# Reading the input already transposed, in 512-token chunks, in a Nyström-attention and int8-FFN kernel

### What does this kernel compute?

```python
# x: (8, 2048, 512) f32; 16 heads of 32; 64 landmarks, each the mean of 32 tokens
qkv = x @ Wqkv + bqkv                      # q, k, v -> heads; q *= 1/sqrt(32)
q_l, k_l = mean of 32 tokens of q, of k
attn1 = softmax(q @ k_l.T); attn2 = softmax(q_l @ k_l.T); attn3 = softmax(q_l @ k.T)
out = attn1 @ (pinv6(attn2) @ (attn3 @ v)) # six Newton-like steps for the inverse
x = layernorm(x + out @ Wout + bout)
# FFN: rows of x and columns of rhs rounded to int8, int32 product, scaled back
x = layernorm(x + ffn(x, rhs))
```

### What was edited?

The kernel is given x a second time, as an input of shape (8, 512, 2048) with the tokens along the last dimension (`x_turned`, arranged on the host ahead of the launch). The transposes on TensorE go. x is brought in by 4 chunks of 512 tokens (1024 KB) into a buffer `XR1` of its own with two slots, that phase 2 overlays; ACT and DVE split and sum it from SBUF, one instruction each for a chunk. The first two chunks are brought in during the drain of the batch before, at other places of the order than the tiles were.

```diff
-AHEAD = 8
-LOADED = 12
+AHEAD = 2
+LOADED = 3
...
     steps = []
-    for c in range(1, CH):
-
-        xt = [("XT", t) for t in range(max(4 * c, AHEAD), 4 * c + 4)]
-        steps += xt[:-1] + [("K", 0, c - 1)] + xt[-1:]
-    steps += [("V", 0, 0), ("LM",), ("K", 0, CH - 1), ("LMT",), ("VT", 0, 0)]
+    for c in range(CH - 1):
+        steps += ([("X", c + AHEAD)] if c + AHEAD < CH else []) + [("K", 0, c)]
+    steps += [("XS",), ("V", 0, 0), ("LM",), ("K", 0, CH - 1), ("LMT",), ("VT", 0, 0)]
...
+        x_c = x_turned.rearrange("b (c p) (t n) -> b t p c n", p=P, n=512)
...
-            def load_x(b, t, tile):
-                if t >= 4:
-                    sp.wait_ge(xt_ready, tile + (1 - 4))
-                sp.dma_start(XR1[:, t % 4, :], x_t[bass.ds(tile, 1)].rearrange("a p d -> p (a d)")
-                             ).then_inc(x_loaded[t % 4], 16)
+            def load_x(b, c, chunks_before):
+                if c >= 2:
+                    sp.wait_ge(xs_done, chunks_before + (c - 1))
+                sp.dma_start(XR1[:, c % 2, :, :], x_c[bass.ds(b, 1), c].rearrange("a p c n -> p (a c) n")
+                             ).then_inc(x_loaded[c % 2], 16)
...
                 if not last:
-                    after = sp.snap(b * TILES + TILES)
+                    sp.wait_ge(c_ready, b * (TILES * 2) + TILES * 2)
+                    load_x(b + 1, 0, b * CH + CH)
                     sp.wait_ge(d_ready, b * (DUOS * 2) + DUOS * 2)
-                    for t in range(AHEAD):
-                        load_x(b + 1, t, after + t)
+                    load_x(b + 1, 1, b * CH + CH)
                     sp.wait_ge(e_ready, b * TILES + TILES)
                     load_value_weights()
-                    for t in range(AHEAD, LOADED):
-                        load_x(b + 1, t, after + t)
+                    for c in range(AHEAD, LOADED):
+                        load_x(b + 1, c, b * CH + CH)
...
# PE: transpose_x and its calls are gone
...
# ACT
-            def x_hi(b, t):
-                act.wait_ge(xt_ready, b * TILES + t + 1)
-                nc.scalar.copy(XH[:, :, t * P:(t + 1) * P],
-                               SBANK[:, (t % 4) * 512:(t % 4 + 1) * 512].rearrange("p (c k) -> p c k", c=KC)
-                               ).then_inc(xt_hi, 1)
+            def x_hi(b, c):
+                act.wait_ge(x_loaded[c % 2], b * 32 + 16 * (c // 2 + 1))
+                nc.scalar.copy(XH[:, :, c * 512:(c + 1) * 512], XR1[:, c % 2, :, :]).then_inc(xt_hi, 1)
...
                     if old and not mid and not last:
-                        for t in range(4, AHEAD):
-                            x_hi(b + 1, t)
+                        x_hi(b + 1, 1)
...
                         first_norm(0)
-                    if ahead:
-                        x_hi(b + 1, 0)
...
                         rounded(0)
-                    if ahead:
-                        x_hi(b + 1, 1)
...
                     if ahead:
-                        x_hi(b + 1, 2)
-                        x_hi(b + 1, 3)
+                        x_hi(b + 1, 0)
...
# DVE
-            def x_lo(b, t):
-                w = SBANK[:, (t % 4) * 512:(t % 4 + 1) * 512]
-                dve.wait_ge(xt_hi, b * TILES + t + 1)
-                nc.vector.tensor_tensor(XL[:, :, t * P:(t + 1) * P], w.rearrange("p (c k) -> p c k", c=KC),
-                                        XH[:, :, t * P:(t + 1) * P].bitcast(F32), sub).then_inc(xt_lo, 1)
-
-                nc.vector.tensor_reduce(XS[:, :, t * 4:(t + 1) * 4],
-                                        w.rearrange("p (c s j) -> p c s j", c=KC, j=SEG), X, ALU.add
+            def x_lo(b, c):
+                toks = slice(c * 512, (c + 1) * 512)
+                dve.wait_ge(xt_hi, b * CH + c + 1)
+                nc.vector.tensor_tensor(XL[:, :, toks], XR1[:, c % 2, :, :], XH[:, :, toks].bitcast(F32), sub
+                                        ).then_inc(xt_lo, 1)
+
+            def x_sums(b, c):
+                nc.vector.tensor_reduce(XS[:, :, c * 16:(c + 1) * 16],
+                                        XR1[:, c % 2, :, :].rearrange("p c (s j) -> p c s j", j=SEG), X, ALU.add
                                         ).then_inc(xs_done, 1)
...
                     if old and not mid and not last:
-                        x_lo(b + 1, 4)
+                        x_lo(b + 1, 1)
                     if old:
                         second_stats(0)
                         second_stats(1)
                     if old and not mid and not last:
-                        for t in range(5, AHEAD):
-                            x_lo(b + 1, t)
+                        x_sums(b + 1, 1)
...
                         first_stats(1)
-                    if ahead:
-                        x_lo(b + 1, 0)
...
                     if ahead:
-                        for t in range(1, 4):
-                            x_lo(b + 1, t)
+                        x_lo(b + 1, 0)
+                        x_sums(b + 1, 0)
```

More of the change, by code:

```diff
@@ L139, in __call__, with build @@
         self.engine.wait_ge(self.sem, self.start + self.loop + self.n)
-def build(nc, x_in, wqkv, bqkv, wout, bout, rhs, out):
+def build(nc, x_in, wqkv, bqkv, wout, bout, rhs, x_turned, out):
     ctx = ExitStack()
@@ L190, in build @@
             KTH, KTL = (sb(n, [P, N], F32R, phase1) for n in ("KTH", "KTL"))
+            with ExitStack() as early:
+                XR1 = sb("XR1", [P, 2, KC, 512], F32, early)
             VH, VL = (sb(n, [P, TILES, P], F32R, phase1) for n in ("VH", "VL"))
@@ L207, in build @@
             SM2 = sb("SM2", [P, PAIRS], F32, phase1)
-        XR1 = E3[:, :].rearrange("p (s d) -> p s d", s=4)
         with ExitStack() as phase2:
@@ L235, in build @@
         r_max, r_all, const_done, start_done = (sem(n) for n in ("r_max", "r_all", "const_done", "start_done"))
-        x_loaded = [sem(f"x_loaded{s}") for s in range(4)]
+        x_loaded = [sem(f"x_loaded{s}") for s in range(2)]
         xr_loaded = [sem(f"xr_loaded{s}") for s in range(2)]
@@ L240, in build @@
         w_loaded = sem("w_loaded")
-        xt_ready, xt_hi, xt_lo, xs_done, xs_hi, xs_lo = (sem(n) for n in (
-            "xt_ready", "xt_hi", "xt_lo", "xs_done", "xs_hi", "xs_lo"))
+        xt_hi, xt_lo, xs_done, xs_hi, xs_lo = (sem(n) for n in (
+            "xt_hi", "xt_lo", "xs_done", "xs_hi", "xs_lo"))
         k_ready, k_hi, k_lo = (sem(n) for n in ("k_ready", "k_hi", "k_lo"))
@@ L317, in batch @@
             def batch(b, last):
-                tiles_before = b * TILES if last else sp.snap(b * TILES)
-                for t in range(LOADED, TILES):
-                    load_x(b, t, tiles_before + t)
+                for c in range(LOADED, CH):
+                    load_x(b, c, b * CH)
                 sp.wait_ge(v_ready, b * (G * CH) + G * CH)
@@ L351, in batch @@
                     sp.dma_start(o_t[bass.ds(t, 1)].rearrange("a p d -> p (a d)"), ZB[:, s, :]).then_inc(stored[s], 16)
-            for t in range(AHEAD):
-                load_x(0, t, t)
+            for c in range(AHEAD):
+                load_x(0, c, 0)
             sp.wait_ge(w_kept, 64)
             load_value_weights()
-            for t in range(AHEAD, LOADED):
-                load_x(0, t, t)
+            for c in range(AHEAD, LOADED):
+                load_x(0, c, 0)
             with sp.Fori(0, BATCH - 1) as b:
@@ L475, in _ @@
             pe.wait_ge(const_done, CONSTANTS)
[L476 to L483, removed]
             def batch(b, last):
@@ L524, in batch @@
                     kind = st[0]
-                    if kind == "XT":
-                        transpose_x(b, st[1])
-                    elif kind == "K":
+                    if kind == "K":
                         _, g, c = st
                         w = work(st)
-                        pe.wait_ge(xt_lo, b * TILES + 4 * c + 4)
+                        pe.wait_ge(xt_lo, b * CH + c + 1)
                         for kc in range(KC):
@@ L735, in batch @@
                 step(DUOS, False, True, True)
-                for t in range(0 if last else 4):
-                    transpose_x(b + 1, t)
                 step(DUOS + 1, False, False, True)
[L739 to L743, removed]
             with pe.Fori(0, BATCH - 1) as b:
@@ L783, in batch @@
                     w = WORK[WORK_BANK[st]] if st in WORK_BANK else None
[L784 to L789, removed]
+                    if kind == "X":
+                        x_hi(b, st[1])
+                    elif kind == "XS":
+                        act.wait_ge(xs_done, (b + 1) * CH)
+                        nc.scalar.copy(XSB[:, :, 0:LM], XS[:]).then_inc(xs_hi, 1)
                     elif kind == "K":
@@ L965, in batch @@
                 step(DUOS + 1, False, False, True)
-            for t in range(AHEAD):
-                x_hi(0, t)
+            for c in range(AHEAD):
+                x_hi(0, c)
             with act.Fori(0, BATCH - 1) as b:
@@ L1031, in batch @@
                     w = WORK[bank] if bank is not None else None
```

(15 more changed lines are left out.)

### What did one profiled run look like?

How to read it: one execution, slowest core, us unless ns; L and a number is a source line. 1 busy time by engine, 2 the same in 40 slices (tenths; PEclk the granted TensorE clock), 3 DMA queues, 4 the chain that set the end, 5 groups by cost and what they waited for, 6 DMA issues and landing times.

```text
span 3736.3 us, 73514 instructions
## 1 busy us (share of the span) xinstructions
PE 3334.3 (89%) x26816; PEld 2887.8 (77%) x26816; DVE 2319.4 (62%) x4397; ACT 1567.8 (42%) x2861; POOL 868.1 (23%) x1451
## 2 busy tenths in 40 slices
PE   4999979999899997999989998899988999889997
PEld 3788867888678886888768887688876888778886
DVE  5436874478643786437863488634885448854587
ACT  2334543345333454334543345433454335533354
POOL 0003520035200352004510045100550005400055
PEclk9999999999899999999989999999999999999998
DMA  4001120011200112000120011200111001210011
GB/s 172 1 1 46 45 91 1 1 46 45 91 1 3 44 45 92 1 24 29 43 88 1 24 35 45 80 1 24 34 56 69 1 29 40 71 43 1 29 40 45
DMA packets 64048, 147.87 MB, mean 40 GB/s; under 512 B 8336, under 2 KB 8336, under 8 KB 59152
## 3 DMA queue, kind: packets, MB, share of 16 engines
q1 hardware_dynamic: 47632, 114.58, 9.2%
q10 hardware_dynamic: 16128, 29.37, 2.1%
HBM read 106.17 MB, written 37.75 MB: 39 GB/s over the span
## 4 chain that ended last, share of the span: by engine, by line
PE 64%; DVE 11%; issue 10%; ACT 7%; POOL 6%; DMA 1%; ACTq 1%; POOLq 0%; SPq 0%; DVEq 0%
PE WORK L470 7%; PE EB L625 7%; PE WORK L472 6%; PE WORK L471 6%; PE SBANK L470 5%; PE SBANK L471 5%; PE SBANK L472 5%; PE EB L603 3%; PE EB L604 3%; PE EB L664 3%; PE WORK L592 3%; PE EB L470 2%; PE EB L471 2%; PE EB L472 2%; DVE ETB L1104 1%
## 5 line engine op out<-in xcount | busy, mean ns | idle before, releaser
L284 POOL TENSOR_TENSOR TINY<-HALF 128x1 f32<-128x1 f32 x8 | 1.5, 193 | 1823.9 <-PE SBANK L472 1823.9
L1104 DVE TENSOR_TENSOR ETB<-WORK,ETB 128x512 fp32r<-128x512 f32 x256 | 176.5, 690 | 356.3 <-ACT ETB L844 356.3
L417 POOL TENSOR_TENSOR PR<-PR,SM 128x1024 f32<-128x1024 f32 x128 | 243.5, 1905 | 354.4 <-DVE SM L1138 345.3
L470 PE MATMUL SBANK<-XH,WQH 128*128 (+1 forms) x1024 | 304.3, 297 | 0.0
L472 PE MATMUL SBANK<-XH,WQL 128*128 (+1 forms) x1024 | 294.5, 288 | 0.0
L471 PE MATMUL SBANK<-XL,WQH 128*128 (+1 forms) x1024 | 294.5, 288 | 0.0
L433 POOL TENSOR_TENSOR ZB<-ZB,X 128x512 f32<-128x512 f32 x128 | 165.1, 1290 | 553.2 <-DVE ZB L1152 553.1
L1043 DVE SCALAR_TENSOR_TENSOR KTL<-WORK,BIAS,KTH 128x512 fp32r<-128x512 f32 x128 | 95.9, 749 | 315.7 <-ACT KTH L793 315.7
L603 PE MATMUL EB<-ETB,VH 128*128 128x256 f32 x1024 | 272.0, 299 | 0.0
L604 PE MATMUL EB<-ETB,VL 128*128 128x256 f32 x1024 | 254.7, 282 | 0.0
L835 ACT ACTIVATE E<-SBANK,NM 128x512 f32<-128x512 f32 x256 | 174.2, 689 | 148.6 <-DVE NM L1099 146.7
(11 more groups left out here) (180 smaller groups left out, 10149.4 us busy)
## 6 DMA issues: line engine op xcount, KB each, us to landing
E<-_attn_hidden_states_dram SPq DMA_DIRECT2D x128, 256.0 KB, 3.4
XR<-_attn_hidden_states_dram SPq DMA_DIRECT2D x128, 256.0 KB, 2.6
out_dram<-ZB ACTq DMA_DIRECT2D x112, 256.0 KB, 2.2
WSH<-wv_split SPq DMA_DIRECT2D x8, 1024.0 KB, 6.7
WSL<-wv_split SPq DMA_DIRECT2D x8, 1024.0 KB, 8.7
WSH<-wo_split SPq DMA_DIRECT2D x8, 1024.0 KB, 5.0
WSL<-wo_split SPq DMA_DIRECT2D x8, 1024.0 KB, 7.2
out_dram<-ZB SPq DMA_DIRECT2D x16, 256.0 KB, 2.7
```

The source lines that it names most:

```text
L417: nc.gpsimd.tensor_tensor(pr, pr, SM[:, s, :].rearrange("p (h a) -> p h a", a=1).to_broadcast([P, HEADS, LM]), ALU.mult).then_inc(b_norm, 1)
L470: nc.tensor.matmul(out_ap, lh, rh, start=start, stop=False)
L1104: nc.vector.tensor_tensor(ETB[:, c % 2, :, P:2 * P], w[:].rearrange("p (k m) -> p k m", k=4), ETB[:, c % 2, :, 0:P].bitcast(F32), sub).the ...
```

### How long did it take before?

| what | value |
|---|---|
| span of the profiled execution | 3736.3 us |
| its own time, median of the launches | 3735.78 us |
| PE busy (matmuls) | 3334.3 us, 89% |
| VectorE busy | 2319.4 us, 62% |
| ScalarE busy | 1567.8 us, 42% |
| GpSimd (POOL) busy | 868.1 us, 23% |
| loads of x for phase 1 (`E<-...`), 256 KB each | x128, median 3.4 us from issue to landing |
| load of a 1024 KB weight part (`WSH<-wo_split`) | x8, median 5.0 us from issue to landing |
| PE transposes of x (`SBANK<-IDENT,E`) | x512, median 273 ns each |
| splits to XH (ACT) and XL (DVE) | x128 each, median 586 and 678 ns |
| sums XS (DVE), 128x512 to 128x16 | x128, median 678 ns |

### What happened to the run time?

New time over old: 1.0101, so slower.

The changed kernel takes 3774.38 us (median of 4 launches, 3772.83 to 3777.55), the kernel before, on the same chip, 3734.56 us (4 launches, 3732.30 to 3736.57). The ratio is 1.0101, 95% interval 1.0087 to 1.0116: about 39 us slower (40 by the medians, 38 by the ratio). The profiled executions span 3775.1 us and 3736.3 us, 38.8 us apart.

The account below looks back on a forecast made before the run. The bound was the handover's chain of waits through GpSimd, ScalarE and VectorE to the landmark matmuls, not PE. About 1 us a batch gained, order costing more: 7 x 4.5 = 31 us, 3767 us, range 3742 to 3788.

Parts of the forecast that it names:

- Transposes were no gain: At the batch handover: the 64 transposes removed per batch lay mostly in PE's idle time, and PE is not the bound.
- The FFN waits for a whole chunk's copy, about 1 us: Drain: ScalarE splits all of chunk 0 (1.9 us instead of 1.06) before rounding for the FFN, FFN about 1 us later.
- VectorE reads the FFN's result 2.8 us later, the last normalisation comes 2.9 us later: Drain: chunk 0's split and sum delay the FFN's result to 516.5 from 513.68; chunk 1's split, normalisations to 522.6 from 519.71.
- K of chunk 1 is rounded behind chunk 3: Next batch's start: VectorE rounds it after 537.9, formerly 529.09; V matmuls take 2.7 us, landmark matmuls start 541.4 instead of 537.33.
- 4.5 us a handover, 31 us in all: Loss from the changed order at the handovers between batches: 7 x 4.5 = 31 us, giving 3767 us.
- The forecast's own chain of starts: Handover starts predicted from FFN to landmark matmuls, the latter near 541.4 instead of 537.33: +4 us.
- a possibility of up to 2 us: Handover before the landmark matmuls: +4 us, possibly 6 if the longer idle drops PE's clock there.
- The load of the last chunk on the path: Chunk 3's load, issued behind the output stores near 526, takes 5 us and lands near 531; copied at 533.4.
- The start, even: First batch's start comes out even: its first load is longer, its splits shorter.
- 2 us a batch of saved overhead: Faster case: VectorE keeps up and chunk 3 arrives early, so saved overhead and transposes count: 3722 us, chance 0.10.

Follow-up runs that it names:

- the drain reordered: Changed kernel with chunk 0's sums moved behind the reading of the FFN's results and chunk 1's split behind the second statistics: 3771.61 us, ratio 1.0085.

### Why was the prediction right?

**The main cause.** The kernel became 1% slower (3774.4 against 3734.6 us) because work that used to be slipped in as pieces of 0.6 us now stands as blocks of 1.9 to 4.4 us in front of other work in the in-order queues of ScalarE and VectorE, at seven handovers between batches. Each handover grew by 5.0 us, from 33.40 to 38.39, and the rest of each batch by 0.6. With K rounded ahead of the chunk splits the kernel took 3754.2 us; with, besides, the drain's two chunks again in pieces of 128 tokens at their old places it took 3740.7 us, 0.9998 of the kernel before (0.9988 to 1.0008), and its handover 34.20 us. New input, 1 MB loads and a TensorE without transposes are all kept in that one, so they are not the main cause. A part may still be theirs: this handover exceeds that of before by 0.8 us, and with K in its old place, all pieces small and no transposes it did so by 2.65 us (3745.5 us in all).

**Transposes were no gain: right.** The forecast said that TensorE was not the bound there and that its 64 transposes a batch lay in idle time. TensorE's busy time fell by 54 us (3334.3 to 3279.8) and the time rose by 39.

**The FFN waits for a whole chunk's copy, about 1 us: right.** FFN matmuls started 8.77 us after the last projection was read (508.51 - 499.74) instead of 7.66 us (511.66 - 504.00), 1.1 us later.

**VectorE reads the FFN's result 2.8 us later, the last normalisation comes 2.9 us later: right.** Means over seven handovers: 2.5 and 3.1 us. With the pieces back in their places both delays were gone but for 0.2 to 0.3 us.

**K of chunk 1 is rounded behind chunk 3, and the V matmuls then stand before the landmark matmuls: right.** They start on the landmarks 15.42 us after the next batch's first ScalarE instruction instead of 13.62. Moving the rounding forward alone brought that to 13.15 us and the kernel to 3754.2 us, about half of the loss.

**The size, 4.5 us a handover, 31 us in all: too small by 1.1 us each.** The forecast's own chain of starts gives 4.1 us, 2.9 up to the last normalisation and 1.2 from there to the landmark matmuls; the sum took 4.5, with a little for the clock. Measured were 3.1 and 1.9 us, and 0.6 us outside the handover. Behind the last normalisation two steps were set too short: ScalarE stood idle for 2.27 us at the turn of the batch loop, so that the copy of chunk 2 ended 6.3 us after that normalisation had started (524.96 - 518.66) and not 4.0, and the load of chunk 3 took 6.5 us and not 5. What else made the sum too small, or was only touched in it:
- The splits, which before read one operand from PSUM, now read two from SBUF, and GpSimd stands still beside them. Its two residual additions took 4.58 us instead of 2.62 and held up the second of VectorE's two second statistics; from the FFN's reading to the last normalisation 0.6 us a handover were lost. When the split was moved beside GpSimd's chain for the variance, a multiplication of 0.19 us took 2.10 us and ate the 1.8 us that the move had gained (3771.6 us). With the sums, which read one operand, in the split's place, every addition took 1.31 us or less and those 0.5 us came back, but the split in its new place cost 0.4 us, so the handover hardly changed; that kernel's 3743.2 us against 3754.2 is not explained by it. The Trainium skill, page "SBUF — State Buffer", section "Who interferes with whom", states this: a VectorE instruction with two SBUF inputs contends with a GpSimd instruction that reads SBUF, and a `tensor_reduce` never does. These traces agree on both, 2.10 us beside the split and 1.31 us at most beside the sums.
- TensorE's clock. After 11 idle us the 12 matmuls of K of chunk 2 took 5.2 us (530.26 to 535.46), granted 0.50 of full speed, the 1.2 GHz level, from 528 to 535 us, where the kernel before was granted 1.00. The forecast had this as a possibility of up to 2 us. In the changed kernel it hardly reached the path: the V matmuls waited for VectorE until 535.4 us anyway. 24 matmuls put into the gap raised the mean granted clock from 0.953 to 0.964 and left the time where it was (3774.9 us). In one of that run's seven handovers K of chunk 2 did run at full clock (3.01 us), and the V matmuls started no earlier. Where the low clock met the V matmuls instead, in that same handover, it cost 2.5 us.
- Behind the handover 0.6 us a period are lost that the handover does not hold. They go with the granted clock: it was 0.9749 on average in these stretches, 0.9766 before, and over all eight traces such a stretch takes 425.1 us at 0.980 and 427.8 us at 0.972. From 570 to 580 us, for one, when PE is 92% busy, the clock was 0.70, and 1.00 before; with the 24 matmuls it was 1.00 there, and the stretches took 426.24 us on average instead of 426.99. No experiment changed the clock there alone, so this is read from the traces and not tested.
- In the old order the transposes had a use: with pieces and order of before but no transposes the kernel took 3745.5 us, ratio 1.0017 (1.0007 to 1.0027), and its handover was still 2.65 us longer than before. K of chunk 2 ran 4.9 to 5.5 us there instead of 3.0, and VectorE waited for it (1.90 us in the first handover). In the one handover where the kernel before had these matmuls at the low clock (5.39 us), the handover took 35.69 us, and 33.34 us in its first.

**The load of the last chunk on the path: tied with VectorE's queue.** It was issued at 521.83 us behind the stores of the outputs and kept ScalarE waiting 2.79 us, until 528.33 us; its copy was done at 530.2 us, just as VectorE, busy with chunk 2 and K of chunk 0 until 530.1 us, became free. Either alone would have held the rest back as long.

**The start, even: nearly.** The first landmark matmuls start at 73.2 us instead of 74.5.

**The way to a faster kernel.** The forecast named 2 us a batch of saved overhead if VectorE kept up. The saved overhead is there (VectorE is busy 8 us less in all, 1 us a batch), but each handover lost five times that.

### What carries over to other kernels?

When small operations are merged into large ones, count the wait of what stands behind them in the in-order queue as well as the instruction overhead they save. At a handover where one engine after the other is waited for, keep the pieces small, or put the readout that frees a buffer ahead of the large block; here one exchanged pair in the order was worth about 20 of 39 us.
When an operand moves from PSUM to SBUF, look at what GpSimd does at that moment: the VectorE operation may last the same, and its neighbour ten times as long.
Taking work out of an engine's idle stretches gains nothing by itself, and may take away what kept its clock up.
Equal times of two kernels do not show equal stages: compare the stage that was changed, and the rest apart from it.

### What did the runs show that was not expected?

- A VectorE operation with two SBUF operands (128x2048, 2.26 us) held a GpSimd operation on one column until its own end: 2.10 us instead of 0.19. It works the other way too: that split took 2.94 us instead of 2.29 when GpSimd's addition was already under way. A sum of the same size (2.28 us) did neither.
- 24 matmuls ahead of a gap did not keep the clock for the stage after it: 5.61 idle us later, 12 matmuls took 5.5 us, as after 4.88 and 11.02 idle us (5.3 and 5.2). After 0.60 us of idle time they took 3.0 us. After 3.15 idle us, in the last handover of the run with the 24 matmuls, they took 3.0 us too, and the next 12, after 3.00 more idle us, took 5.5.
- ScalarE stands idle for 1.9 to 2.6 us between the last normalisation and the next batch's first instruction in six of the seven handovers of every kernel, and for none in the seventh, where the last batch follows as straight code and not as a turn of the loop. The seventh handover is 1.6 to 2.0 us shorter than the others in the changed kernel (36.88 against 38.5 to 38.9 us).
- Two edits that each leave VectorE's work the same length moved the time by 20 us (K rounded first) and by less than could be told apart (the drain reordered), because of what stood beside them.
